# Sinkhorn normalisation in two halves of four images, with two sums over partitions per round

## The edit

The gate values are treated as two halves of four images each. Every VectorE operation of a round is issued once for each half on half as many elements, the two halves in turn; TensorE makes two products with ones per round, the one of the first half into bank 0, that of the second into bank 1. In place of the wait for the end of each operation just issued, each operation waits for the one of its own half that it needs, on a semaphore for each half. Later users of the semaphores for the sums count from the new totals.

```diff
@@ -850,21 +851,78 @@
-            sums(G2).then_inc(s_part, 1)
-            V.tensor_scalar(G, A, 1.0 / SGATE, CLIP_EPS, ALU.mult, ALU.max)
-
+            HB = B // 2
+            halves = [(slice(h * KX // 2, (h + 1) * KX // 2), slice(h * K // 2, (h + 1) * K // 2),
+                       slice(h * BX // 2, (h + 1) * BX // 2)) for h in range(2)]
+
+            def expert_sums(a, h):
+
+                e, _, c = halves[h]
+                V.tensor_reduce(part[:, c].rearrange("p (b j) -> p b j", b=HB),
+                                a[:, e].rearrange("p (b j t) -> p b j t", b=HB, j=X), AX.X, ALU.add).then_inc(s_part, 1)
+
+            for h in range(2):
+                expert_sums(G2, h)
+            V.tensor_scalar(G, A, 1.0 / SGATE, CLIP_EPS, ALU.mult, ALU.max).then_inc(s_sink[0], 1)
+            dve.wait_ge(s_sink[0], 1)
+
+
+            def step(r, i, h):
+
+                return 1 - h + 5 * r + i
+
+            def reciprocal_of_sums(r, h):
+
+                c = halves[h][2]
+                dve.wait_ge(s_sum, 2 * r + h + 1)
+                V.reciprocal(inv[:, c], bank[h][:, 0:BX // 2]).then_inc(s_sink[h], 1)
+
+            def times_inverse_sums(r, h):
+
+                e, _, c = halves[h]
+                dve.wait_ge(s_sink[h], step(r, 1, h))
+                V.tensor_tensor(A[:, e].rearrange("p (b t j) -> p b t j", b=HB, j=X),
+                                G[:, e].rearrange("p (b t j) -> p b t j", b=HB, j=X),
+                                inv[:, c].rearrange("p (b j) -> p b j", b=HB).unsqueeze(2).to_broadcast([P, HB, TB, X]),
+                                ALU.mult).then_inc(s_sink[h], 1)
+
+            def row_sums(r, h):
+
+                e, k, _ = halves[h]
+                dve.wait_ge(s_sink[h], step(r, 2, h))
+                V.tensor_reduce(row[:, k], A[:, e].rearrange("p (k j) -> p k j", j=X), AX.X, ALU.add).then_inc(s_sink[h], 1)
+
...
             for r in range(ROUNDS):
-                if r > 0:
-                    chain(V.tensor_tensor(by_expert(A), by_expert(G2),
-                                          row_r[:, :].rearrange("p (b t) -> p b t", b=B).unsqueeze(2).to_broadcast([P, B, X, TB]),
-                                          ALU.mult))
-                    sums(A).then_inc(s_part, 1)
-                dve.wait_ge(s_sum, r + 1)
-                chain(V.reciprocal(inv[:, :], total))
-                chain(V.tensor_tensor(by_tile(A), by_tile(G), to_tiles(inv[:, :]), ALU.mult))
-                chain(V.tensor_reduce(row[:, :], tiles(A), AX.X, ALU.add))
-                chain(V.reciprocal(row_r[:, :], row[:, :]))
+                for h in range(2):
+                    reciprocal_of_sums(r, h)
+                    times_inverse_sums(r, h)
+                for h in range(2):
+                    row_sums(r, h)
+                for h in range(2):
+                    reciprocal_of_rows(r, h)
+                if r + 1 < ROUNDS:
+                    for h in range(2):
+                        times_inverse_rows(r, h)
+                    for h in range(2):
+                        dve.wait_ge(s_sink[h], step(r, 5, h))
+                        expert_sums(A, h)
+            for h in range(2):
+                dve.wait_ge(s_sink[h], step(ROUNDS - 1, 4, h))
             chain(V.tensor_tensor(tiles(G), tiles(A), rows_(row_r[:, :]), ALU.mult))
             V.engine_nop().then_inc(s_gates, 1)
...
             for r in range(ROUNDS):
-                pe.wait_ge(s_part, r + 1)
-                nc.tensor.matmul(bank[0][:, 0:BX], ones1[:, :], part[:, :], start=True, stop=True).then_inc(s_sum, 1)
+                for h in range(2):
+                    pe.wait_ge(s_part, 2 * r + h + 1)
+                    nc.tensor.matmul(bank[h][:, 0:BX // 2], ones1[:, :], part[:, h * BX // 2:(h + 1) * BX // 2],
+                                     start=True, stop=True).then_inc(s_sum, 1)
                 if r > 0:
                     expert_rest(r - 1)
```

More of the change, by code:

```diff
@@ L259, in linear_attention_moe_kernel @@
         s_part = sem("parts_of_sum_done")
+        s_sink = [sem(f"sinkhorn_half{h}_steps") for h in range(2)]
         s_sum = sem("sum_done")
@@ new lines, in row_sums, with reciprocal_of_rows, times_inverse_rows @@
+            def row_sums(r, h):
+                e, k, _ = halves[h]
+                dve.wait_ge(s_sink[h], step(r, 2, h))
+                V.tensor_reduce(row[:, k], A[:, e].rearrange("p (k j) -> p k j", j=X), AX.X, ALU.add).then_inc(s_sink[h], 1)
+            def reciprocal_of_rows(r, h):
+                k = halves[h][1]
+                dve.wait_ge(s_sink[h], step(r, 3, h))
+                V.reciprocal(row_r[:, k], row[:, k]).then_inc(s_sink[h], 1)
+            def times_inverse_rows(r, h):
+                e, k, _ = halves[h]
+                dve.wait_ge(s_sink[h], step(r, 4, h))
+                V.tensor_tensor(A[:, e].rearrange("p (b j t) -> p b j t", b=HB, j=X),
+                                G2[:, e].rearrange("p (b j t) -> p b j t", b=HB, j=X),
+                                row_r[:, k].rearrange("p (b t) -> p b t", b=HB).unsqueeze(2).to_broadcast([P, HB, X, TB]),
+                                ALU.mult).then_inc(s_sink[h], 1)
@@ L962, in _ @@
             chain(V.scalar_tensor_tensor(lim[:, :], prev[:, :], 1.0, thr_need[:, 1], ALU.add, ALU.add))
-            dve.wait_ge(s_sum, ROUNDS + 1)
+            dve.wait_ge(s_sum, 2 * ROUNDS + 1)
             chain(V.tensor_tensor(lim[:, :], lim[:, :], total, ALU.subtract))
@@ L981, in _ @@
             starts(prefix)
-            dve.wait_ge(s_sum, ROUNDS + 2)
+            dve.wait_ge(s_sum, 2 * ROUNDS + 2)
             counts = bank[0][:, BX:2 * BX].rearrange("p (b j) -> p j b", b=B)
@@ L1306, in _ @@
             expert_rest(X - 1)
-            pe.wait_ge(s_part, ROUNDS + 1)
+            pe.wait_ge(s_part, 2 * ROUNDS + 1)
             nc.tensor.matmul(bank[0][:, 0:BX], before[:, :], part[:, :], start=True, stop=True).then_inc(s_sum, 1)
-            pe.wait_ge(s_part, ROUNDS + 2)
+            pe.wait_ge(s_part, 2 * ROUNDS + 2)
             nc.tensor.matmul(bank[0][:, 0:BX], before[:, :], part[:, :], start=True, stop=True)
```

## The computation

```python
def _sinkhorn(logits, num_iters=8, eps=1e-6):
    t = jnp.log(jnp.clip(logits, eps, None))
    for _ in range(num_iters):
        t = t - jax.nn.logsumexp(t, axis=-2, keepdims=True)   # over the 4096 tokens
        t = t - jax.nn.logsumexp(t, axis=-1, keepdims=True)   # over the 8 experts
    return jnp.exp(t)
...
x = x + _L0_attn_ref(_layernorm(x), wq, wk, wv, wo)
xh = _layernorm(x)[:, None]
gates = _sinkhorn(jnp.einsum('bhnd,hde->bhne', xh, gate_w))
gate_values, routed_idx = jax.lax.top_k(jnp.swapaxes(gates, -2, -1), m)   # m = 512 tokens for each expert
...   # each expert multiplies its rows, the product is weighted with the gate and added to x
```

## Baseline

| | |
|---|---|
| median of 3 executions | 1206.34 us (1205.66 to 1208.68) |
| profiled execution | 1207.77 us, span 1206.0 us |
| DVE busy | 1034.2 us (86%) |
| PE busy | 968.0 us (80%) |
| ACT busy | 722.9 us (60%) |
| chain that ended last, largest share | DVE 49% |

### One profiled run, no edit

The page is one execution under the profiler, slowest core; times in us unless marked ns, Lnnn a source line. Parts: engine busy times, 40 slices in busy tenths (PEclk is TensorE's granted clock), DMA queues, the critical chain, the costliest instruction groups (busy, mean ns, idle before and its releaser), DMA issues.

```text
span 1206.0 us, 25862 instructions
## 1 busy us (share of the span) xinstructions
PE 968.0 (80%) x7748; PEld 709.1 (59%) x7749; DVE 1034.2 (86%) x2135; ACT 722.9 (60%) x1823; POOL 626.1 (52%) x1097
## 2 busy tenths in 40 slices
PE   7999999999999999998426542121659999999995
PEld 6988888888888888886112221111535555555552
DVE  5999999999999999998899977898757777777774
ACT  3567777777777777777713345402635555555552
POOL 7876656566666656662000000015936666666664
PEclk9999999999999999999867865565679999999998
DMA  5547777676777767674822100000024555545541
GB/s 176 150 136 246 245 237 249 230 249 226 248 242 243 248 229 247 228 252 183 334 84 70 35 0 0 0 1 0 1 70 160 168 166 166 163 164 171 169 148 48
DMA packets 59320, 192.41 MB, mean 160 GB/s; under 512 B 10462, under 2 KB 10462, under 8 KB 59232
## 3 DMA queue, kind: packets, MB, share of 16 engines
q1 hardware_dynamic: 42912, 143.30, 35.7%
q0 software_dynamic: 16320, 47.98, 12.1%
HBM read 103.43 MB, written 93.32 MB: 163 GB/s over the span
## 4 chain that ended last, share of the span: by engine, by line
DVE 49%; PE 24%; issue 12%; POOL 9%; ACT 3%; POOLq 1%; DMA 1%; SPq 0%; DVEq 0%; ACTq 0%
DVE y_pair L747 10%; DVE stats L737 10%; DVE big L758 9%; DVE qkv L751 4%; POOL big L484 3%; PE bank L1350 2%; PE q_banks L1372 2%; PE q_banks L1373 2%; PE q_banks L1374 2%; PE bank L1372 2%; PE bank L1374 2%; PE bank L1373 2%; PE bank L1157 2%; DVE mvx L742 2%; POOL qT L464 2%
## 5 line engine op out<-in xcount | busy, mean ns | idle before, releaser
L1171 PE MATMUL q_banks<-w_hi,y_pair 128*128 128x200 f16 x1024 | 258.7, 253 | 4.6 <-DVE g_lo L771 4.0
L1172 PE MATMUL q_banks<-w_lo,y_pair 128*128 128x200 f16 x1024 | 258.0, 252 | 0.0
L1173 PE MATMUL q_banks<-w_hi,y_pair 128*128 128x200 f16 x1024 | 258.0, 252 | 0.0
L545 ACT ACTIVATE squares<-big,mvx 128x512 f16<-128x512 f32 x256 | 186.2, 729 | 65.8 <-DVE big L758 65.8
L395 POOL TENSOR_SCALAR y<-big,nm,rs 128x512 f32<-128x512 f32 x256 | 194.7, 768 | 14.0
L538 ACT ACTIVATE y_pair<-bank 128x512 f16<-128x512 f32 x256 | 152.8, 597 | 65.5 <-PE bank L1157 65.5
L747 DVE TENSOR_TENSOR y_pair<-bank,y_pair 128x512 f16<-128x512 f32 x256 | 174.7, 682 | 10.5 <-ACT y_pair L538 10.2
L737 DVE BATCH_NORM_STATS2 stats<-big 128x6 f32<-128x512 f32 x256 | 174.8, 684 | 0.0
L1157 PE MATMUL bank<-ident,y 128*128 128x128 f32 x1024 | 155.2, 275 | 1.6 <-POOL y L395 1.3
L1157 PEld LDWEIGHTS bank<-ident,y 128*128 128x128 f32 x1024 | 126.2, 141 | 47.0 <-POOL y L395 3.2
L473 POOL DMA_INDIRECT out_dram<-big,idx_s x100 | 102.5, 1025 | 70.8 <-issue 70.8
(11 more groups left out here) (262 smaller groups left out, 2496.5 us busy)
## 6 DMA issues: line engine op xcount, KB each, us to landing
big<-in_L_attn_x_dram SPq DMA_DIRECT2D x128, 512.0 KB, 4.4
out_dram<-big SPq DMA_DIRECT2D x128, 512.0 KB, 2.9
big<-in_L_ffn_experts_dram SPq DMA_DIRECT2D x8, 1024.0 KB, 5.5
big<-out_dram,idx_g POOLq DMA_INDIRECT x104, 3.4
out_dram<-big,idx_s POOLq DMA_INDIRECT x100, 2.8
big<-in_L_attn_wo_dram SPq DMA_DIRECT2D x2, 128.0 KB, 2.9
big<-in_L_attn_wq_dram SPq DMA_DIRECT2D x1, 128.0 KB, 2.7
big<-in_L_attn_wk_dram SPq DMA_DIRECT2D x1, 128.0 KB, 3.0
```

The source lines that it names most:

```text
L545: nc.scalar.activation(squares[:, k % 4], xr[:, m % RING, i], ACT.Square, bias=mvx[:, k, 0:1], scale=-1.0, accum_out=ssq1[:, k:k + 1]).the ...
L1171: nc.tensor.matmul(o, y_hi[:, k % 4, f], w_hi[:, c, w], start=c == 0, stop=False)
L1172: nc.tensor.matmul(o, y_hi[:, k % 4, f], w_lo[:, c, w], start=False, stop=False)
L1173: ins = nc.tensor.matmul(o, y_lo[:, k % 4, f], w_hi[:, c, w], start=False, stop=c == CH - 1)
```

## Expected

VectorE alone was taken to bound the rounds: 12.40 us durations + 0.20 gaps - 0.90 overlap = 11.70 us against 12.76, so 1.06 us over about seven rounds, 7.4 us. Forecast 1199.0 us, range 1196.5 to 1203.0.

## On the chip

The edit saved 0.83% of the run time.

The changed kernel takes 1197.02 us (median of 5, 1194.6 to 1199.86), the kernel before in the same comparison 1206.84 us. The ratio is 0.9917, with a 95% interval of 0.9896 to 0.9937: about 10 us faster.

A forecast was written before the change was run, and what follows sets the result against it.

The forecast's parts named there:

- VectorE alone sets the pace: In one stretch of about 100 us, VectorE is busy every round except the TensorE wait and gaps before dependent operations.
- all of the saving reaches the end: ScalarE's expert work ends 3.03 us before it gets the gates, so the whole saving was to reach the kernel's end.
- Its reason for the margin: At ScalarE's wait for the gates: a shorter round eats less than a third of the 3.03 us.
- a round's durations after the change: VectorE's halved operations in a round: 2 x (0.357 + 4 x 1.222 + 0.955) = 12.40 us, more than before.
- a straight line through two sizes: Reciprocals of 256 (1.753 us) and 64 elements (0.56) put 128 at about 0.955 and 32 at about 0.357.
- both of TensorE's sums arriving while the other half is worked on: In each round, VectorE's wait of 0.78 us for TensorE's sum over partitions disappears under the other half's work.
- The forecast round: A round after the change: 12.40 + 0.20 - 0.90 = 11.70 us, 1.06 us less than 12.76.
- the gain of 7.4 us: Over the rounds: 1.06 us less in each of about seven rounds that count.
- charged 0.10 us: Two of twelve successions per round, each inverse into its product, are dependent neighbours and cost +0.10 us each.
- early start of 0.09 us: Ten of twelve successions per round overlap, each starting 0.09 us before its predecessor's end: 0.90 us off.
- The last round was taken to come out even: The last round has neither the second product nor new sums, so no gain was counted there.
- The prediction's way to a slower kernel: Waits before each operation stop overlap; twelve successions cost 0.10 us each, round 13.6 us, kernel 1212 us; slower: chance 0.04.

## Afterwards

### Why the prediction was right

**The main cause.** The kernel is faster because, with two halves of independent data in turn, VectorE no longer stands still at the end of an operation or during TensorE's sum: a Sinkhorn round fell from 12.76 to 11.44 us, and the rounds together gave 9.14 of the 9.9 us between the two profiled spans. Another 0.68 us was there before the first operation that the change touches and is not its gain; the divided sums ahead of the first round took 0.18 us back. With the same halves and the same two banks, but each operation waited for straight away, a round took 12.96 us and the kernel 1209.68 us, slower than the 1207.55 us of the kernel before on the same chip.

**How the gain divides.** From the first inverse of the rounds to ScalarE's start on the gates, four kernels took:

| | us | less than the row above |
|---|---|---|
| before | 98.86 | |
| undivided operations, only the nops behind the waits dropped | 95.92 | 2.94 |
| two halves, but the first inverse waits for both sums | 94.99 | 0.93 |
| the change | 89.72 | 5.27 |

Each row is one profiled execution. In this order the steps add up to the 9.14 us. The largest is TensorE's second sum falling under VectorE's work: 4.6 of the 5.27 us are idle time of VectorE. In the middle step 0.4 us are shorter waits for TensorE (4.6 us in sum against 5.0), so the early starts of VectorE's own operations little more than pay for the longer work of twelve operations in place of six. The dropped nops are about a third of the gain; the prediction had no term for them.

**Where the path is.** The prediction said that VectorE alone sets the pace in these rounds and that all of the saving reaches the end, since ScalarE finished its share of the expert weights 3.03 us before it got the gates. That held: the idle time ahead of the gates fell to 2.03 us and did not run out, and from the gates to the end the kernel took 499.1 us before and 498.9 us after. Its reason for the margin, that a shorter round eats less than a third of it, was loose: 1.06 us is 35% of 3.03 us, and the shorter rounds took little of what was lost. The last round was only 0.13 us shorter; most of the 1.00 us is that TensorE starts on the expert weights behind the second sum, at 688.22 us, 0.59 us after the first inverse of the last round, where before it started 0.25 us ahead of that inverse (696.89 against 697.14 us).

**What the halves cost.** The prediction put a round's durations after the change at 12.40 us, 0.9 us more than the 11.5 us of the six undivided operations, by a straight line through two sizes (0.955 us for the inverse of 128 elements, 0.357 us for that of 32). Where the halves run one after another, the records are 0.953 and 0.357 us. With the operations one after another this term was exact, and it is why halving without overlap loses. In the changed kernel the records add up to 12.21 us.

**What the hidden sum is worth.** The prediction counted on both of TensorE's sums arriving while the other half is worked on. In the changed kernel no wait for TensorE is left. With the first inverse made to wait for both sums, VectorE idled for 0.5 to 0.73 us in each of the seven later rounds, and those rounds took 5.3 us more; the kernel took 1202.89 us.

**What was off: the gaps.** The forecast round was 11.70 us and the measured one 11.44 us, so the gain of 7.4 us came out at 9.1 us in the rounds, and the kernel's 1197.02 us lies only 0.5 us above the lower end of the forecast range. Two terms of the sum were mis-sized, in equal parts.

- A product right behind the inverse that it needs was charged 0.10 us. That was read from the kernel before, where a nop stands behind each wait; the change drops the nops too, and the gap is 0.03 to 0.04 us. Twice a round, this is 0.13 us. The undivided kernel without nops has the same small gap, and took 1203.86 us.
- An operation that does not need its predecessor was credited with an early start of 0.09 us. Against durations of 12.40 us it is a little more: 12.40 + 2 x 0.035 - 11.44 = 1.03 us over ten successions, 0.10 us each, another 0.13 us a round. The overlap of the records is no larger than credited (0.08 us each); the rest is that the records themselves are shorter, 12.21 us a round.

The last round was taken to come out even; from its first inverse to the end of the last product it took 0.13 us less.

**Why the other side did not come.** The prediction's way to a slower kernel was that the waits now ahead of each operation would stop the overlap, for 1212 us. A wait that is already met stopped nothing: the operations behind such waits still start early. The run that took the overlap away by waiting at once for the operation just issued gave 1209.68 us: slower, as feared, but by 2.1 us and not by some 6 us. Its round was 12.96 us and not 13.6, because ten of the twelve gaps without a nop were 0.02 to 0.04 us and not 0.10.

**What the runs leave open.** The shares in the table hold in its order; measured singly, with the other parts present, they come out otherwise: overlap 1.5 us a round against 0.93 us of longer work. Nothing was tried with more than two parts. When each operation is waited for at once, a product comes some 0.11 us behind its short inverse, against 0.03 to 0.04 us in the change; the doubled wait is no sufficient reason, since the other operations of that run stand behind two waits as well and come 0.02 to 0.04 us behind their predecessors. The cause was not followed up.

**The count of operations.** The rules for kernel authors in the Trainium skill's page "VectorE: DVE Perf Modes" advise for chained VectorE operations: "Minimize op *count*, not sems". This case agrees in part: six operations more add 0.93 us to a round's durations. But twice the operations took 11.44 us a round in place of 12.76, and waiting for each at once, with the operations unchanged, cost 1.5 us. The page "Vector Engine (DVE) Microarchitecture Reference" of the Trainium skill, section "Measured stream behaviour on trn2", gives about 75 ns per instruction after queue overlap beside the time of its elements. The trace shows somewhat less: two products of 1024 elements and the start of what follows lie 628.17 - 625.96 = 2.21 us apart, 1.105 us each, of which 1.067 us are elements (2.292 us for 2048 less 1.225 us for 1024), so 0.04 us remain; for the sums over tokens, by the same working, it is 0.06 us.

### What to carry to other kernels

Where one engine runs a chain in which each operation needs the one before, split the data into two independent parts and take them in turn, with each wait placed ahead of the operation that needs it, not behind the one that makes it. Price it from the trace before: the added fixed cost of each extra operation (here 0.16 us when nothing overlaps) against the gap at each dependent succession, the early start at each independent one, and the round trip to the other engine that now falls under work. Here halving paid only through those last terms; with a wait left behind each operation it lost 2.1 us.

### What was not expected of the hardware

A nop behind a wait on VectorE is not free: dependent operations lie 0.10 us apart with it and 0.03 to 0.04 us without it, five times a round in the undivided kernel. And records of VectorE operations come out shorter where they start before the operation ahead has ended (920 against 953 ns for the same inverse; the product behind its own inverse, which starts after that has ended, has 1225 ns either way), so a sum of durations from an overlapping trace under-counts what the same operations take one after another; what can be carried over is the distance from start to start.
